# Two transformer layers on one core: pairs of PSUM banks drained by one instruction of 1024 columns

### What is the reference?

```python
# layer 0
h1 = _ln(x, n1_g, n1_b);  x = _attn(h1, h1, q1, k1, v1, o1_w, o1_b, heads) + x
h2 = _ln(x, n2_g, n2_b);  x = _attn(h2, context, q2, k2, v2, o2_w, o2_b, heads) + x
proj = _ln(x, n3_g, n3_b) @ ff_w1 + ff_b1
a, g = jnp.split(proj, 2, axis=-1)
x = a * jax.nn.gelu(g, approximate=False) @ ff_w2 + ff_b2 + x
# layer 1: the same shape, with an attention of
q, k, v = fq_sym(x @ Wq), fq_sym(ctx @ Wk), fq_sym(ctx @ Wv)
w = jax.nn.softmax(jnp.einsum('bhnd,bhmd->bhnm', q, k) * dh ** -0.5, axis=-1)
w = fq_zero(w)      # round(w / delta) * delta, delta = max(w) / 255
out = jnp.einsum('bhnm,bhmd->bhnd', w, v)
```

### Which lines change?

Attention 0 joins attention 2 in working on pairs: a unit of `score`, `exp` and `even` there is two banks, an aligned pair out of the eight, and two ring slots, also aligned. One instruction of 128 x 1024 now drains a pair, where there were two of 128 x 512; TensorE's matmuls are the same. A pair has a semaphore of its own. Ring slots that are skipped to stay aligned have no user. The scheduler's constants are new, the second pass of layer 1 (`exp2`, `even2`, ...) has constants of its own, and a new term SKEW shifts a task's cost by its batch; so the order of the work is new as well.

```diff
-UNITS = (20, 5, 10, 5)
+UNITS = (10, 5, 10, 5)
-WAITING = {"PE": 1.5733, "ACT": 0.2382, "DVE": 0.413, "POOL": 0.0719, "SP": 0.1333}
-PER_WAY = 0.0421
+WAITING = {"PE": 1.776, "ACT": 0.2575, "DVE": 0.3193, "POOL": 0.0885, "SP": 0.1277}
+PER_WAY = 0.0439
...
+def kind(t):
+    stage, key = t
+    if not isinstance(key, tuple):
+        return stage, key
+    return stage + "2" * (len(key) > 2 and key[1] is True), key[0]
+
+def batch(key):
+    return key[2 if isinstance(key[1], (bool, str)) else 1]
...
-            add("exp", (a, rounds, b, u), [("PE", 0.23, 0), ("ACT", 1.16 if a == 2 else 0.58 if v else 0.5, 0)], first, ("exp", (a, rounds, b, u - 1)),
+            add("exp", (a, rounds, b, u), [("PE", 0.23, 0), ("ACT", 1.03 if a == 2 else 0.93 if a == 0 else 0.58 if v else 0.5, 0)], first, ("exp", (a, rounds, b, u - 1)),
...
-                add("even", (a, rounds, b, u), [("DVE", 0.68 if a == 2 else 0.34, 0)],
+                add("even", (a, rounds, b, u), [("DVE", 0.6 if a == 2 else 0.34, 0)],
...
-            add("score", (a, b, u), [("PE", 0.23, 0), ("DVE", 1.2 if a == 2 else 0.6, 0)], ("score", (a, b, u - 1)),
+            add("score", (a, b, u), [("PE", 0.23, 0), ("DVE", 0.6 if a % 2 else 1.1, 0)], ("score", (a, b, u - 1)),
...
-            cost = wait - PER_WAY * way[t] - ADVANTAGE.get((stage, key[0] if isinstance(key, tuple) else key), 0.0)
+            cost = wait - PER_WAY * way[t] - ADVANTAGE.get(kind(t), 0.0) + SKEW.get(kind(t), 0.0) * skew[t]
...
 def slots(key):
-    return 2 if key[0] == 2 else 1
+    return 2 if key[0] in (0, 2) else 1
+
+def ring_of(plan, stage):
+    users, at = [], {}
+    for t in plan:
+        if t[0] == stage:
+            n = slots(t[1])
+            users += [None] * (len(users) % n)
+            at[t] = len(users)
+            users += [t[1]] * n
+    return at, users
...
 class Banks, __init__:
+            if stage in ("score", "exp") and slots(key) == 2:
+                i = min((i for i in range(0, n, 2) if i not in held and i + 1 not in held),
+                        key=lambda i: max(last[i:i + 2]))
+                sem = n + i // 2
+                count[sem] = count.get(sem, 0) + 1
+                for k in (i, i + 1):
+                    use(k, sem)
+                    last[k] = at
+                self.of[t], self.done[t] = [i, i + 1], [(sem, count[sem])] * 2
+                continue
...
-        banks = [ctx.enter_context(nc.psum_tensor(f"bank{i}", [128, 512], F32)) for i in range(8)]
+        bank = ctx.enter_context(nc.psum_tensor("bank", [128, 8, 512], F32))
...
 exp, ScalarE:
-                    for k in range(slots(key)):
-                        i = ex[stage, key] + k
-                        if k:
-                            filled(act, stage, key, k)
...
-                        A(E[:, i % RING, :], bank(stage, key, k)[:, :], ACT.Exp,
-                          scale=SCALE if a < 2 else qs[:, a - 2, 8:9]).then_inc(*release(stage, key, k))
+                    if n == 2:
+                        filled(act, stage, key, 1)
+                        src = pair_of(stage, key)
+                    else:
+                        src = p.rearrange("p (s c) -> p s c", s=1)
+                    A(E[:, i % RING:i % RING + n, :], src, ACT.Exp,
+                      scale=SCALE if a < 2 else qs[:, a - 2, 8:9]).then_inc(*done)
...
 score, VectorE:
                     elif a == 2:
-                        for k in range(2):
-                            filled(dve, stage, key, k)
-                            V.tensor_reduce(mz[:, 2 * b:2 * b + 2, 2 * u + k],
-                                            bank(stage, key, k)[:, :].rearrange("p (f w) -> p f w", w=w), X, ALU.max,
-                                            negate=True).then_inc(*release(stage, key, k))
-                        continue
+                        dst = mz[:, 2 * b:2 * b + 2, 2 * u:2 * u + 2].rearrange("p i k -> p k i")
...
+                    if slots(key) == 2:
+                        filled(dve, stage, key, 1)
+                        src = pair_of(stage, key).rearrange("p k (f w) -> p k f w", w=w)
...
+                    V.tensor_reduce(dst, src, X, ALU.max, negate=True).then_inc(*release(stage, key))
...
 even, VectorE:
-                        V.tensor_scalar(EB[:, r % RING, :], E[:, i % RING, :], MAGIC, -MAGIC, ALU.add, ALU.add
-                                        ).then_inc(rounded, 1)
+                    V.tensor_scalar(EB[:, r % RING:r % RING + n, :], E[:, i % RING:i % RING + n, :], MAGIC, -MAGIC,
+                                    ALU.add, ALU.add).then_inc(rounded, 1)
```

More of the change, by code:

```diff
@@ L70 @@
-HOP = 0.2
+UNITS = (10, 5, 10, 5)
+WAITING = {"PE": 1.776, "ACT": 0.2575, "DVE": 0.3193, "POOL": 0.0885, "SP": 0.1277}
+PER_WAY = 0.0439
+ADVANTAGE = {("band", 3): 1.6, ("columns", 0): 1.7, ("context", 0): 13.3, ("ctxk", 1): -1.4, ("ctxk", 3): -0.2,
+             ("ctxv", 1): 1.0, ("ctxv", 3): -7.4, ("down", 0): 1.8, ("down", 1): 0.4, ("even2", 2): -0.1,
+             ("exp", 2): 3.0, ("exp2", 2): -0.8, ("fetchk", 0): 12.1, ("fetchk", 1): -0.5, ("fetchq", 0): 7.6,
+             ("fetchq", 1): 1.2, ("gate", 0): -0.8, ("gate", 1): -1.0, ("gelu", 0): 1.4, ("gelu", 1): -1.6,
+             ("load", 1): 8.2, ("load", 2): 5.8, ("load", 3): -0.2, ("load", 4): 8.0, ("lrow", 2): -0.5,
+             ("lrow", 3): 0.2, ("maxrow", 0): -0.2, ("maxrow", 1): 2.1, ("maxturn", 2): 0.2, ("maxturn", 3): 1.9,
+             ("norm", 1): 0.5, ("norm", 2): -0.8, ("norm", 3): 0.2, ("norm", 4): -2.8, ("norm", 5): -0.8,
+             ("out1", 0): 0.6, ("out1", 1): 0.3, ("out1", 2): 1.7, ("out1", 3): 0.3, ("out2", 1): -0.2,
+             ("out2", 2): -1.6, ("out2", 3): -0.1, ("out3", 0): 0.6, ("out3", 1): 0.3, ("out3", 2): -0.8,
+             ("out3", 3): -1.2, ("parts", 2): 5.5, ("parts2", 3): -6.3, ("peak", 2): 2.1, ("peak", 3): -4.2,
+             ("projk", 0): 1.3, ("projk", 2): 0.1, ("projq", 1): 0.4, ("projq", 2): -1.8, ("projq", 3): -6.4,
+             ("projv", 0): -0.5, ("pv", 1): -0.3, ("pv", 3): 0.2, ("quant", 2): 0.5, ("quant", 3): -20.9,
+             ("quantv", 2): 9.1, ("quantv", 3): 6.5, ("round", 3): 5.4, ("rows", 2): 0.4, ("rows", 3): -3.9,
+             ("rstd", 0): -0.4, ("rstd", 1): 4.5, ("rstd", 2): -0.3, ("rstd", 3): 4.4, ("rstd", 4): -2.2,
+             ("rstd", 5): -1.2, ("score", 2): 0.4, ("score", 3): 2.5, ("sendk", 0): 1.7, ("sendk", 1): 5.2,
+             ("sendq", 0): -0.2, ("sendq", 1): -0.8, ("turn", 2): 1.8, ("wmax", 2): 0.8, ("wmax", 3): -0.8,
+             ("xn", 0): -0.9, ("xn", 3): -0.1, ("xn", 4): 13.2, ("xn", 5): -0.8, ("zmin", 2): 3.0}
@@ new lines @@
+SKEW = {("ctxk", 3): -0.3, ("down", 0): -0.2, ("down", 1): 1.3, ("even2", 2): 0.1, ("fetchk", 1): -0.2,
+        ("fetchq", 1): -0.3, ("gelu", 1): -0.5, ("lrow", 2): 0.4, ("maxrow", 1): 0.2, ("maxturn", 3): -0.1,
+        ("norm", 0): -0.4, ("norm", 1): -0.1, ("norm", 2): -0.1, ("out1", 2): 1.9, ("out2", 1): 0.2, ("out3", 0): 0.1,
+        ("out3", 1): 0.1, ("out3", 2): 0.1, ("out3", 3): -0.1, ("parts2", 2): -0.9, ("parts2", 3): -2.0,
+        ("round", 2): -0.5, ("rows", 2): 0.4, ("rstd", 1): -0.5, ("rstd", 3): 1.1, ("rstd", 4): -0.7, ("rstd", 5): 0.2,
+        ("score", 2): 0.1, ("sendk", 0): -1.9, ("turn", 3): 0.2, ("xn", 0): -2.2, ("xn", 2): -0.1, ("xn", 3): -0.4,
+        ("xn", 5): -1.9}
@@ L259, in whole_plan @@
     ready = [t for t in task if not missing[t]]
+    skew = {t: batch(t[1]) if isinstance(t[1], tuple) and t[0] not in ("quant", "peak") else 0 for t in task}
     free = dict.fromkeys(WAITING, 0.0)
@@ L280, in ring_free @@
         if key[0] % 2 and exps:
-            k = next((e for e in reversed(exps) if e[0] % 2 == 0), None)
+            k = next((e for e in reversed(exps) if e is not None and e[0] % 2 == 0), None)
             if k is not None:
-                own = [i for i, e in enumerate(exps) if group(e) == group(k)]
-                if len(own) < 4 and n + 5 - len(own) > own[0] + RING:
+                own = [i for i, e in enumerate(exps) if e is not None and group(e) == group(k)]
+                if len(own) < 4 and n + 6 - len(own) > own[0] + RING:
                     return None
         at = 0.0
-        for i in range(slots(key)):
-            if n + i >= RING:
-                e = exps[n + i - RING]
+        n += n % slots(key)
+        for i in range(n, n + slots(key)):
+            e = last_user(exps, i)
+            if e is not None:
                 user = ("even", e) if e[1] else group(e)
@@ L298, in even_free @@
         at, n = 0.0, len(rounds)
-        for i in range(slots(key)):
-            if n + i >= RING:
-                if group(rounds[n + i - RING]) not in done:
+        n += n % slots(key)
+        for i in range(n, n + slots(key)):
+            e = last_user(rounds, i)
+            if e is not None:
+                if group(e) not in done:
                     return None
-                at = max(at, done[group(rounds[n + i - RING])])
+                at = max(at, done[group(e)])
```

(106 more changed lines are left out.)

43 lines of the change are left out of this document (22 added, 21 removed).

### Where does the old version spend its time?

The page is one execution under the profiler, slowest core; times in us unless marked ns, Lnnn a source line. Parts: engine busy times, 40 slices in busy tenths (PEclk is TensorE's granted clock), DMA queues, the critical chain, the costliest instruction groups (busy, mean ns, idle before and its releaser), DMA issues.

```text
span 606.4 us, 10693 instructions
## 1 busy us (share of the span) xinstructions
PE 475.2 (78%) x3929; PEld 317.9 (52%) x3929; DVE 354.9 (59%) x817; ACT 317.0 (52%) x635; POOL 65.6 (11%) x108
## 2 busy tenths in 40 slices
PE   3756786878898996888755899747898479689998
PEld 1523454544467575677612234223456467467987
DVE  6689846585353447165799853045676686365432
ACT  3310363536475655542504487969996337695221
POOL 5480000000010412022000000000001300001000
PEclk9775899999799999899955565775557869799999
DMA  3467354420102011003000000000000000000000
GB/s 94 71 126 192 84 122 76 91 29 24 46 19 50 4 46 42 2 1 80 2 1 1 1 1 2 2 1 1 2 2 1 2 1 3 0 2 2 11 12 22
DMA packets 17038, 19.23 MB, mean 32 GB/s; under 512 B 2156, under 2 KB 14796, under 8 KB 16988
## 3 DMA queue, kind: packets, MB, share of 16 engines
q1 hardware_dynamic: 16860, 18.56, 13.9%
q0 software_dynamic: 128, 0.00, 0.0%
HBM read 14.45 MB, written 3.85 MB: 30 GB/s over the span
## 4 chain that ended last, share of the span: by engine, by line
PE 28%; DVE 17%; ACT 9%; issue 5%; POOL 0%; ACTq 0%; DVEq 0%; POOLq 0%
ACT E L1235 6%; DVE k_rg L1459 6%; PE bank L1071 4%; PE bank L1128 4%; PE bank L1127 4%; PE bank L1139 3%; PE bank L1019 2%; DVE k_rg L1466 2%; PE bank L953 2%; PE bank L1064 1%; DVE k_rg L1398 1%; PE bank L1033 1%; ACT outT L1253 1%; DVE kx_rg L1490 1%; DVE Q L1399 1%
## 5 line engine op out<-in xcount | busy, mean ns | idle before, releaser
L1235 ACT ACTIVATE E<-bank,qs 128x512 f32<-128x512 f32 x200 | 121.5, 753 | 24.6 <-PE bank L1019 19.9
L1466 DVE TENSOR_REDUCE mx<-bank 128x2 f32<-128x512 f32 (+1 forms) x100 | 61.4, 678 | 47.0 <-PE bank L990 47.0
L1235 ACT ACTIVATE E<-bank 128x512 f32<-128x512 f32 x100 | 52.9, 619 | 16.9 <-PE bank L1027 14.8
L668 POOL TENSOR_SCALAR ve<-mv 128x2 f32<-128x2 f32 x24 | 5.2, 218 | 493.2 <-DVE mv L1311 493.1
L1459 DVE TENSOR_REDUCE k_rg<-bank 128x2 f32<-128x512 f32 x80 | 49.3, 682 | 10.7 <-PE bank L977 10.5
L1127 PE MATMUL bank<-hA,F1A 128*128 128x256 f32 x160 | 48.4, 383 | 0.6 <-ACT hB L1185 0.6
L1128 PE MATMUL bank<-hB,F1B 96*128 96x256 f32 x160 | 48.4, 383 | 0.0
L1490 DVE TENSOR_SCALAR kx_rg<-E 128x512 bf16<-128x512 f32 x100 | 38.1, 422 | 15.9 <-ACT E L1235 9.4
L1203 ACT COPY Q<-bank 128x768 bf16<-128x768 bf16 x28 | 22.3, 823 | 42.1 <-PE bank L953 42.1
L990 PE MATMUL bank<-k_rg,Q 125*128 125x256 bf16 x160 | 29.5, 321 | 17.1 <-DMA Q<-q_parts 6.5
L953 PE MATMUL bank<-identb,Q 128*128 128x128 bf16 x280 | 26.6, 264 | 18.2 <-DVE Q L1421 7.1
(11 more groups left out here) (201 smaller groups left out, 913.6 us busy)
## 6 DMA issues: line engine op xcount, KB each, us to landing
Q<-q_parts SPq DMA_DIRECT2D x24, 240.0 KB
q_parts<-k_rg SPq DMA_DIRECT2D x8, 240.0 KB, 3.3
k_rg<-k_parts SPq DMA_DIRECT2D x8, 160.0 KB
k_parts<-k_rg SPq DMA_DIRECT2D x5, 240.0 KB, 5.3
k_rg<-k_parts SPq DMA_DIRECT2D x4, 240.0 KB
k_rg<-k_parts SPq DMA_DIRECT2D x8, 80.0 KB
F1A<-in_L_xattn_ff_w SPq DMA_DIRECT2D x1, 640.0 KB, 6.3
F1A<-in_L_xattn_Wff SPq DMA_DIRECT2D x1, 640.0 KB, 4.7
```

The lines of the kernel that those rows point to most:

```text
L1235: A(E[:, i % RING, :], bank(stage, key, k)[:, :], ACT.Exp, scale=SCALE if a < 2 else qs[:, a - 2, 8:9]).then_inc(*release(stage, key, k))
L1466: V.tensor_reduce(dst, bank(stage, key)[:, :].rearrange("p (f w) -> p f w", w=w), X, ALU.max, negate=True).then_inc(*release(stage, key))
```

### How fast was the old version?

| | |
|---|---|
| median of 3 runs | 606.0 us (604.89 to 607.89) |
| profiled execution, its own time | 608.12 us |
| span in its profile | 606.4 us |
| TensorE (PE) busy, its matmuls | 475.2 us, 78% of the span, 3929 |
| VectorE (DVE) busy | 354.9 us, 59%, 817 instructions |
| ScalarE (ACT) busy | 317.0 us, 52%, 635 instructions |
| GpSimd (POOL) busy | 65.6 us, 11% |
| mean granted TensorE clock | 0.828 of full speed |

### Did it help?

The changed kernel takes 589.78 us (median of 4 runs, 588.63 to 592.13) where the kernel before took 606.94 us (4 runs, 604.89 to 614.22) beside it: about 17 us off. The profiled execution took 589.04 us, with a span of 587.3 us and a mean granted clock of 0.843.

What follows compares the result with a forecast made beforehand. It took two stretches of the quantised self-attention as bound by draining score blocks from PSUM, on ScalarE (350 to 450 us) and VectorE (300 to 350 us). Sum: 606 - 7 - 3 - 2 = 594 us, range 581 to 607 us, 8 times in 10.

Steps and rivals of the forecast that it cites:

- the new order I price at zero, with a spread of several microseconds: Whole kernel: the new order of the work was counted as 0 us, give or take several microseconds.
- 7 us from exponentials: Second layer's self-attention, 350 to 450 us: 63 merged pairs save 8 to 15 us of ScalarE, counted as 7 us.
- 3 us from maxima: Second layer's self-attention, 300 to 350 us, VectorE: 32 merged pairs of row maxima at 100 ns each give 3 us.
- The term of 235 ns per pair of exponentials: ScalarE, 350 to 450 us: of 607 ns per exponential about 370 are columns; merging saves at most the other 235 ns.
- at a low clock: 350 to 450 us: TensorE, busy 80.9 of 100 us, soon becomes the limit, so exponentials give only 7 us.
- The first layer's wide instructions: First self-attention, within 50 to 200 us: TensorE busy 36 to 43 of 50 us, so merged blocks give only 2 us.
- The way to slower that was named: Each of 120 exponential pairs may expose one more 377 ns score matmul; a third doing so costs 15 us; slower 0.16.

### Why was the prediction right in size and wrong in its place?

The kernel went from 606.94 to 589.78 us. The forecast was 594 us, within 581 to 607, faster; that held. What it was summed from did not: it counted 12 us, all from wide instructions, and the largest share came from the order, which it had put at nothing. That the total fell within the range was partly luck.

**The main cause, which the forecast priced at zero, is the new order of the first layer's tasks.** With all wide instructions in place and the whole work in the old order the kernel took 611.26 us, 1.003 of the kernel before. With only the first layer's tasks put into the new order it took 588.40 us, 0.966 of it. With the new order and narrow instructions it took 595.08 us, 0.978. In the traces the part ahead of the second layer's first quantisation takes 291.7 us before and 278.1 us after the change; TensorE has the same 1683 matmuls there and is idle for 10.8 us less. The prediction's step "the new order I price at zero, with a spread of several microseconds" is the one that failed: in the traces the order was worth 21 us of that part with wide instructions (299.4 to 278.1), and 16 us (291.7 to 275.4) with narrow ones, which kept the pairs of banks.

**Where the order gains.** TensorE was busy 25.8 of 35 us between 125 and 160 us before, and 30.7 us after; between 160 and 200 us, 36.6 of 40 against 39.0. There the rest of the first layer's self-attention and its cross-attention share TensorE. The two stretches, before and then after, and the matmuls of the cross-attention's scores (duration in ns, first and last start):

```profile
125.00:160.00 35.00, 25.79 (x242) 15.40 (x241) 21.24 (x46) 15.01 (x33) 0.93 (x2) 0.94 0.14 33
160.00:200.00 40.00, 36.58 (x318) 26.01 (x320) 17.22 (x47) 25.70 (x53) 2.78 (x6) 0.97 0.12 27
...
125.00:160.00 35.00, 30.73 (x352) 20.44 (x354) 24.37 (x45) 22.74 (x39) 1.67 (x4) 1.00 0.29 60
160.00:200.00 40.00, 38.98 (x348) 28.16 (x338) 20.89 (x62) 25.11 (x52) 2.77 (x6) 1.00 0.16 38
...
L990 PE MATMUL bank<-kx_rg,Q x160: 189/193/242, 119.9 to 232.0; 125*128 125x64 bf16 x160
L1056 PE MATMUL bank<-kx_rg,Q x160: 189/193/204, 142.7 to 210.1; 125*128 125x64 bf16 x160
```

With the old order up to the self-attention's last score block (about 137 us) and the new one behind it the time was 0.986 of the kernel before, with the halves exchanged 1.000; both halves new gave 0.969. No single wait explains it. The one that the traces offered, 8.3 us for the cross-attention's queries, was taken away by leaving their transfers out of the kernel before: the time fell by 2 us only, and the wait for the feed-forward's gated activations grew from 3.6 to 7.5 us. With the transfers left out of both kernels the change gained as much as with them. Two marks tell every kernel with the new order behind 137 us from those with the old one there. The cross-attention's last scores come at 207 to 220 us in place of 227 to 242. And ScalarE, which changes between exponentials and the feed-forward's activation function, loads a function table four times ahead of the quantisation in place of six, at 1.28 us each. In the kernel before TensorE isn't seen to wait for exponentials around those loads, and no run changed either mark alone, so which decisions of the order matter stays open.

**The gain of the wide instructions in the second layer: right in kind, half the size in the old order.** The forecast was 7 us from exponentials and 3 us from maxima in the second layer's self-attention. With pairs there alone and the old order the kernel was 5.2 us faster (0.9915). The term of 235 ns per pair of exponentials was called an upper estimate; the traces give 146 ns: two exponentials of 512 columns occupy ScalarE for 2 x 96.7 / 160 = 1.21 us in the new order with narrow instructions, one of 1024 for 85.0 / 80 = 1.06 us. It was too large because it took 0.73 ns for a column, from a copy of 256 and an exponential of 512, and the mean of 607 ns for a narrow exponential. Where one exponential directly follows another in the traces, narrow ones start 570 ns apart and wide ones 997 ns (medians): 0.83 ns a column, which leaves 143 ns for a pair. Maxima save 2 x 49.3 / 80 - 46.7 / 40 = 0.065 us a pair, not 0.10. So 80 pairs take 11.7 us off ScalarE and 40 pairs 2.6 us off VectorE, and 5.2 us reach the end in the old order.

The prediction stopped the gain at TensorE, busy "at a low clock". The traces show something else that it left out. Behind the start of the quantisation TensorE's idle time did not fall: 64.5 us before, 67.1 us with pairs there alone. Its busy time did, 250.2 to 242.4 us for the same 2246 matmuls, while the mean granted clock rose from 0.74 to 0.77. All three kernels with wide instructions and the second layer's old order show it (242.4 to 243.0 us), and none of the two with narrow ones (249.7 and 250.2 us). So the 5.2 us came with a higher granted clock and not with fewer waits of TensorE; why the clock rose no run isolates. In the new order, narrow against wide, both fell: 251.6 to 247.1 us of busy time, 68.0 to 62.1 us of idle time.

The Trainium skill, "ScalarE: Activation LUTs", section "Rules for kernel authors", budgets about 0.3 us per activation whose bias is read as a [128, 1] operand, and 0.83 ns per element. By that an estimate is 0.73 us for 512 columns and 1.15 us for 1024; the second layer's exponentials, whose scale is read from memory, lasted 725 and 1130 ns. Such durations are no measure of what merging saves: two narrow ones less a wide one would be 320 ns, but they overlap their neighbours, and 146 ns is what ScalarE's busy time fell by.

**The first layer's wide instructions: expected to give 2 us, no gain was seen.** With the new order the part ahead of the quantisation is 2.7 us longer with wide instructions (278.1 us) than with narrow ones (275.4 us). That is not clear of noise: in the old order the same part, unchanged, took 291.7 us in one kernel's trace and 293.8 us in another's. With the old order, pairs in the first self-attention do cost: the kernel took 1.003 of the kernel before with them and 0.992 with pairs in the second layer alone, and the part was 5.6 us longer (299.4 against 293.8 us). There pairs of banks also came in, and a pair stood where its first unit had stood, so it isn't the instruction alone.

**The way to slower that was named** (a pair waits until both halves are filled and is given back whole, 15 us, and with a worse order 616 us) may be what showed in the old order, with 611.26 us in place of a gain, but in the first layer and smaller; no run separates waiting for both halves from the changed places of the blocks. In the new order TensorE waits 3.6 us in the first layer for exponentials ahead of the weights' products, where the kernel before waits 0.4 us; with narrow instructions in the new order it is 2.2 us, so the larger part of that comes with the order.

**The halves support each other.** In the traces of the second layer the new order cost 4.9 us with narrow instructions (319.6 against 314.7 us) and none with wide ones (309.2 us, and 308.7 us in the old order). So wide instructions are worth about 10 us there in the new order and 5 us in the old one. In the first layer the new order gains with either width; over the whole kernel, wide instructions in the old order gave nothing.

### What carries over to other kernels?

When a change widens instructions and makes the static order anew, price the two apart: put the new instructions into the old order and the old instructions into the new order, and compare all versions up to a mark in the work that they share. Read the saving of a merged pair from the distance between consecutive starts (here 143 ns), not from the mean duration (320 ns), and then see in the traces whether the time came off another engine's waits or off its busy time. A wait of several microseconds in a list of waits is no gain yet: take away what is waited for, and see whether the time follows.

### What did the runs show of the hardware?

Merging two instructions of 512 columns did not save the same everywhere: 146 ns per pair of exponentials in the second layer's self-attention, but 2 x 41.1 / 80 - 38.6 / 40 = 63 ns in the first one's. The narrow exponentials of the first last 604 ns and start 477 ns apart where they follow each other directly, those of the second last 725 ns and start 570 ns apart. The shape is the same; the second layer's have a scale read from memory, and whether that is the cause was not tested.

TensorE's mean granted clock differs between traces for the same work. Between 125 and 160 us it was 0.94 in the kernel before, with 25.8 us of matmuls, and 0.85 with 29.3 us once the query transfers were left out; the part ahead of the mark then had the same 1683 matmuls in 230.8 us of busy time in place of 225.0. The second of these executions took 610.69 us where the median of its kernel is 606.84, so one trace each can't tell whether the missing wait or the execution lowered the clock.
